# Rounding two weight matrices to ternary on VectorE instead of GpSimd, in a fused scan and feed-forward layer

## The chip, the core and the metric

The kernel runs on one core of a Trainium2 chip. The core has a matrix engine (TensorE, PE in the profile), VectorE (DVE), ScalarE (ACT), GpSimd (POOL) and SyncE (SP), which here issues nearly all DMAs. Each engine takes its instructions in order, and the engines wait for one another by semaphores. The metric is the time of one execution on the device, in microseconds (us); smaller is better.

## What is computed

The input X is 4 x 1024 x 256 in fp32. It is normalised once (`xn`); two branches read `xn`, and both are added to X. In short:

```python
xn = layernorm(x)
# branch 1: a gated scan over the 1024 positions
Z = layernorm(xn) * gamma + beta
A = sigmoid(Z @ Wa.T + ba);  P = cumprod(A, axis=1)
S = cumsum((Z @ Wb.T + bb) / (P + 1e-8), axis=1)
attn = (Z @ Wc.T + bc) * (P * (h0 + S)) + xn
# branch 2: a feed-forward layer with ternary weights
def ternary(w):
    scale = max(mean(abs(w)), 1e-8)
    return clip(round(w / scale), -1, 1)
ffn = gelu(xn @ ternary(W1).T + b1) @ ternary(W2).T + b2
out = x + attn + ffn
```

W1 is 1024 x 256 and W2 is 256 x 1024, both fp32.

## The kernel before

**Tiles and parts.** The four batches are four tiles `t` of 1024 positions. Rows are held with 128 positions on the partitions (eight groups of 256 columns), then turned so that features lie on the partitions. To keep fp32's precision with f16 matmuls, each operand is split into a high and a low f16 part: `x_hi` and `x_lo` from `xn`, `z_hi` and `z_lo` from the second norm `zn`, `g_hi` and `g_lo` from the gelu's output. ScalarE mostly makes the high parts and VectorE the low ones; GpSimd makes `g_lo` (`low_gelu`, L364), a `tensor_tensor` with both inputs in SBUF.

**Ternary weights.** ScalarE sums the magnitudes of W1 and W2 (L419), TensorE averages them over the partitions (L528), VectorE floors the mean and takes the reciprocal (`scale`, L787 to L791, semaphore `scale_ready`). GpSimd's `ternary` (L347 to L356) then rounds with three `tensor_scalar` instructions over 128 x 2048 fp32: times the reciprocal plus a large rounding constant, a min and max, minus the constant into f16. It counts up `w1_ternary` or `w2_ternary`, on which SP waits before it transposes the matrix by DMA into `w1T` (L278) or `w2T` (two transposes, L283). W2's rounding waits in GpSimd for `bias_ready` as well.

**Queues of tile 0.** The order on each engine is written out by hand.

- SP: loads, `x_hi`'s transpose, the load of x's tile 2, the wait for `w1_ternary` and W1's transpose (L277, L278), `x_lo`'s transpose (L279), the load of tile 3, the wait for `w2_ternary` and W2's transposes; then tile 1's `z_hi`, `z_lo` and `x` transposes.
- GpSimd: inverse roots (`norm_rsqrts`, L310) for tile 0, `high_first_x` (L343), W1's rounding, W2's rounding, and then for each tile the eight `low_gelu` (L364). Behind the fourth of tile 0 (f = 3) stand the inverse roots of tile 1 and its second norm `zn` (L323).
- VectorE: first norms `xn` (L715), the low weights `w_lo` (L743), `scale`, the decay scans (`keep`, L803), `low_x` (L758), `beta_dots` (L773) and `biases`, the two `term` (L813), then for e = 0, 1 `advance` (a scan, L823) and `read` (L830); behind that `statistics(1)` (`bn`, L691) and `moments(1)` (L695 to L711) of tile 1, on which the inverse roots of tile 1 wait; then tile 1's `xn`.
- TensorE: gate, input and read projections of tile 0 (`project`, L536, 12 matmuls for one of 128 features), the up blocks f = 0 to 7 (L603, 8 matmuls each; the first needs `w1T`, `x_hi`, `x_lo` and `term`; f = 2 and 3 need the two `read`), the down projection's high part (L618, needs `w2T`), and then tile 1's gates (`project_gates`, which needs tile 1's turned `z_hi` and `z_lo`), then the down projection's low part, which needs all eight `g_lo`. Tiles 1 to 3 follow in a similar order.
- ScalarE: gates, logs and sigmoids of tile 0, then gelus (L481) and the casts to `g_hi` (L465). In program order the cast of block f comes behind the gelu of block f + 1.

Of the kernel before, what the change touches and what calls it, by code (L numbers as in the profile page):

```python
# [6 lines left out]
ALU = mybir.AluOpType  # L7
# [17 lines left out]
ROUNDER = 1.5 * 2.0**23  # L25
# [4 lines left out]
def build(nc, X, Wa, ba, Wb, bb, Wc, bc, gamma, beta, h0, W1, b1, W2, b2, out):  # L30
# [18 lines left out]
    with ExitStack() as ctx:  # L49

        def sb(name, shape, dt=F32):
            return ctx.enter_context(nc.sbuf_tensor(name, shape, dt))
# [57 lines left out]
        per_scale = sb("per_scale", [P, 2])  # L110
# [8 lines left out]
        def flat(t, a, b):  # L119
            return t[:, a:b, :].rearrange("p a b -> p (a b)")  # L120

        w_proj = flat(gelu, 0, 2)[:, 0:NPROJ * D].rearrange("p (j d) -> p j d", d=D)
        w1_rows = flat(g_hi, 0, 4).bitcast(F32)
        w1_tern = flat(g_lo, 0, 2)
        magnitudes = flat(g_lo, 4, 6)
        w2_rows = flat(gate[1], 0, 2)
        w2_tern = flat(g_lo, 6, 8)
# [23 lines left out]
        bias_ready = sem("bias_ready")  # L151
# [3 lines left out]
        scale_ready = sem("scale_ready")  # L155
        w1_rounded = sem("w1_rounded")
        w1_ternary = sem("w1_ternary")
        w1_turned = sem("w1_turned")
        w2_rounded = sem("w2_rounded")
        w2_ternary = sem("w2_ternary")  # L160
# [66 lines left out]
        @block.sync  # L227
        def _(sp):
            n = SUBS // PIECES
            for i in range(PIECES):  # L230
                sp.dma_start(tile_rows(0, i * n, n).rearrange("p (s d) -> p s d", d=D),
                             x_rows[:, 0, i * n:(i + 1) * n, :]).then_inc(piece_loaded[i], 16)
            sp.wait_ge(piece_loaded[PIECES - 2], 16)
            sp.dma_start(w1_rows.rearrange("p (f d) -> p f d", d=D),
                         W1.rearrange("(f p) d -> p f d", p=P)).then_inc(w1_loaded, 16)
            for i, w in ((1, Wb), (2, Wc)):
                sp.dma_start(w_proj[:, i * KB:(i + 1) * KB, :],
                             w.rearrange("(k p) d -> p k d", p=P)).then_inc(proj_loaded[i], 16)
            sp.wait_ge(w1_loaded, 16)
            sp.dma_start(w2_rows.rearrange("p (k f) -> p k f", f=FF),  # L240
                         W2.rearrange("(k p) f -> p k f", p=P)).then_inc(w2_loaded, 16)

            def load_x(t):
                sp.dma_start(tile_rows(t, 0, SUBS).rearrange("p (s d) -> p s d", d=D),
                             x_rows[:, t]).then_inc(x_loaded[t], 16)

            def turn_z(t):
                for src, dst, made, turned in ((z_hi_rows, z_hi[t % 2], z_hi_made, z_hi_turned),
                                               (z_lo_rows, z_lo[t % 2], z_lo_made, z_lo_turned)):
                    sp.wait_ge(made, t)  # L250
                    if t >= 2:
                        sp.wait_ge(read_summed, KB * (t - 1))
                    sp.dma_start_transpose(dst[:].rearrange("p s k q -> p (s k) q"), src[:]).then_inc(turned, 16)

            def turn_x_part(t, src, dst, made, turned):
                if t >= 1:
                    sp.wait_ge(up_summed, FB * t)
                sp.wait_ge(made, t + 1)
                sp.dma_start_transpose(dst[:].rearrange("p s k q -> p (s k) q"), src[:]).then_inc(turned, 16)

            def turn_x_hi(t):
                turn_x_part(t, x_hi_rows, x_hi, x_hi_made, x_hi_turned)

            def turn_x_lo(t):
                turn_x_part(t, x_lo_rows, x_lo, x_lo_made, x_lo_turned)

            def store(t, i):
                sp.wait_ge(out_done, PAIRS * t + i + 1)
                sp.dma_start(out_rows[:, t, 2 * i:2 * i + 2, :],
                             tile_rows(t, 2 * i, 2).rearrange("p (s d) -> p s d", d=D)).then_inc(out_stored, 16)  # L270

            sp.wait_ge(proj_loaded[2], 16)
            load_x(1)
            turn_x_hi(0)
            sp.wait_ge(x_loaded[1], 16)
            load_x(2)
            sp.wait_ge(w1_ternary, 1)  # L277
            sp.dma_start_transpose(w1T[:].rearrange("p f k q -> p (f k) q"), w1_tern).then_inc(w1_turned, 16)  # L278
            turn_x_lo(0)  # L279
            load_x(3)  # L280
            sp.wait_ge(w2_ternary, 1)
            for k in range(KB):
                sp.dma_start_transpose(w2T[:, :, k * P:(k + 1) * P], w2_tern[:, k * FF:(k + 1) * FF]  # L283
                                       ).then_inc(w2_turned, 16)
            turn_z(1)
            turn_x_hi(1)
            turn_x_lo(1)
            for t in range(TILES):
                for i in range(PAIRS):
                    store(t, i)  # L290
                if t + 2 < TILES:
                    turn_z(t + 2)
                    turn_x_hi(t + 2)
                    turn_x_lo(t + 2)
            sp.wait_ge(out_stored, 16 * PAIRS * TILES)

        @block.gpsimd
        def _(pool):
# [45 lines left out]
                                                 minus_mean[:, 0, s:s + 1], scaled_rstd[:, s:s + 1], ALU.add, ALU.mult)  # L344
                mm.then_inc(x_hi_made, 1)

            def ternary(m, rows_of, tern, rounded, done):  # L347

                pool.wait_ge(scale_ready, m + 1)
                nc.gpsimd.tensor_scalar(rows_of, rows_of, per_scale[:, m:m + 1], ROUNDER,  # L350
                                        ALU.mult, ALU.add).then_inc(rounded, 1)
                pool.wait_ge(rounded, 1)
                nc.gpsimd.tensor_scalar(rows_of, rows_of, ROUNDER + 1.0, ROUNDER - 1.0,
                                        ALU.min, ALU.max).then_inc(rounded, 1)
                pool.wait_ge(rounded, 2)
                nc.gpsimd.tensor_scalar(tern, rows_of, -ROUNDER, 1.0, ALU.add, ALU.mult).then_inc(done, 1)  # L356

            def low_gelu(t, f):
                pool.wait_ge(g_hi_done, FB * t + f + 1)
                if t >= 1 and f == 0:  # L360
# [8 lines left out]
            norm_rsqrts(0, slice(HSUBS, SUBS), 8)  # L369
            pool.wait_ge(zn_done, SUBS)  # L370
            high_first_x()
            ternary(0, w1_rows, w1_tern, w1_rounded, w1_ternary)
            pool.wait_ge(bias_ready, 2)
            ternary(1, w2_rows, w2_tern, w2_rounded, w2_ternary)
            for t in range(TILES):
                for f in range(FB):
                    low_gelu(t, f)
# [303 lines left out]
        def _(dve):  # L681
            ALL = slice(0, SUBS)

            def statistics(t, s0=0, s1=SUBS):
                for s in range(s0, s1):
                    if t == 0:
                        if s % (SUBS // PIECES) == 0:
                            dve.wait_ge(piece_loaded[s // (SUBS // PIECES)], 16)
                    elif s == 0:
                        dve.wait_ge(x_loaded[t], 16)  # L690
                    nc.vector.bn_stats(bn[:, s, :], tile_rows(t, s, 1)).then_inc(bn_done, 1)  # L691
# [72 lines left out]
            def low_x(t):  # L764
                dve.wait_ge(xn_done, SUBS * t + SUBS)
                low_rows(x_lo_rows, x_hi_rows, xn, x_hi_made, t + 1, x_lo_turned, 16 * t, x_lo_made)

            def beta_dots(j0, j1):

                for j in range(j0, j1):  # L770
                    if j % KB == 0:
                        dve.wait_ge(proj_loaded[j // KB], 16)
                    nc.vector.scalar_tensor_tensor(beta_terms[:, j, :], w_proj[:, j, :], 1.0, beta_rows[:],  # L773
                                                   ALU.mult, ALU.mult,
                                                   accum_out=beta_sums[:, j:j + 1]).then_inc(beta_summed, 1)
# [11 lines left out]
            def scale(m, mean):  # L787
# [2 lines left out]
                dve.wait_ge(mean_floored, m + 1)  # L790
                nc.vector.reciprocal(per_scale[:, m:m + 1], scales[:, m:m + 1]).then_inc(scale_ready, 1)  # L791

            def place_zero(t):

                dve.wait_ge(gate_done, KB * t + 1)
                nc.vector.memset(gate_slot(t, 0)[:, 0:1], 0.0).then_inc(zero_placed, 1)
                dve.wait_ge(zero_placed, t + 1)
# [28 lines left out]
            def read(t, e):  # L826
                n = KB * t + e + 1
                dve.wait_ge(state_done, n)
                dve.wait_ge(read_summed, n)
                nc.vector.scalar_tensor_tensor(state[:, e, :], read_slot(t, e)[:],  # L830
                                               bias_scaled[:, 2 * KB + e:2 * KB + e + 1], state[:, e, :],
                                               ALU.add, ALU.mult).then_inc(read_done, 1)
# [31 lines left out]
            decay(0, 0)  # L864
            decay(0, 1)
            low_x(0)
            beta_dots(KB, NPROJ)
            biases(1, KB, NPROJ)
            nc.vector.tensor_scalar(state0_scaled[:], par[:, STATE0:STATE0 + KB], PROJ_SCALE, None,
# [4 lines left out]
            for e in range(KB):  # L874
                advance(0, e)
                read(0, e)
            statistics(1)
            moments(1, 2, 2 * SUBS)
            shifts(0)
# [50 lines left out]
```

## Time and profile before

| | us |
|---|---|
| median of 3 runs | 222.93 |
| lowest, highest | 221.52, 223.0 |
| the profiled execution | 223.4 |
| its span in the profile | 221.6 |

| engine | busy us | share of the span |
|---|---|---|
| TensorE matmul | 197.4 | 89% |
| GpSimd | 139.7 | 63% |
| VectorE | 138.7 | 63% |
| ScalarE | 137.9 | 62% |

A time in a row is counted from the span's start. Engines are named by the short names above; L364 is line 364 of the kernel. `out<-in` names what an instruction writes and reads, by the kernel's names, with buffer numbers left out; where several names share one memory the profile shows one of them. So W1's rounding shows as `g_hi<-g_hi` and `g_lo<-g_hi`, W2's as `gate<-gate` and `g_lo<-gate`. "x4" counts instructions. What stands in brackets behind a row is idle time of the engine ahead of it, and whose end ended it.

### The profile page before, as it was taken

To read this page: it belongs to the slowest core of one execution; us is meant where nothing else is said; L and a number is where in the kernel's file an instruction comes from. 1 tells how busy PE (TensorE), PEld (TensorE's weight loads), DVE (VectorE), ACT (ScalarE), POOL (GpSimd) and SP (SyncE) were. 2 spreads that over 40 slices of the span, in tenths; PEclk is the share of its full clock that TensorE was granted. 3 is DMA by queue.
4 is the path that set the end of the run, shared out by engine and by line. 5 is a ranking of instruction groups with operands and counts; after the bars stand their busy time and mean duration, and the time that the engine had idled before them with its cause. 6 is when DMAs were issued, how large, how long until landed. Compare 5 with 4: busy or idle time off the path is not lost.

```text
span 221.6 us, 3068 instructions
## 1 busy us (share of the span) xinstructions
PE 197.4 (89%) x1190; PEld 119.6 (54%) x1190; DVE 138.7 (63%) x215; ACT 137.9 (62%) x129; POOL 139.7 (63%) x117
## 2 busy tenths in 40 slices
PE   5779099769792899999999999999999999999994
PEld 4545044323491367444449884444489844445983
DVE  3798999993369966986996249667143316262022
ACT  2168338449973069989399865693998345648200
POOL 1676603987999999659839980399296005671900
PEclk9969979999999599999999999999999999999999
DMA  6789946540009904650063037500540220000014
GB/s 193 236 295 227 274 82 115 169 95 0 3 1 197 182 4 142 142 95 3 1 128 61 3 121 163 95 3 0 97 92 3 95 95 3 0 0 0 3 47 142
DMA packets 44197, 19.99 MB, mean 90 GB/s; under 512 B 33796, under 2 KB 43928, under 8 KB 44184
## 3 DMA queue, kind: packets, MB, share of 16 engines
q1 hardware_dynamic: 43728, 19.40, 36.3%
q10 hardware_dynamic: 456, 0.40, 0.6%
q8 instruction: 9, 0.15, 0.3%
q14 instruction: 4, 0.03, 0.1%
HBM read 7.22 MB, written 4.19 MB: 52 GB/s over the span
## 4 chain that ended last, share of the span: by engine, by line
PE 68%; DVE 13%; POOL 6%; issue 5%; DMA 4%; ACT 2%; SPq 0%; DVEq 0%
PE slot L536 24%; PE slot L618 22%; PE slot L603 19%; DVE state L823 3%; DVE xn L715 3%; PE slot L613 2%; DMA rows<-in_L_attn_X_dram 2%; POOL rsqrts L310 2%; DMA z_hi<-z_hi_rows 2%; POOL zn L323 2%; POOL g_lo L364 2%; DVE keep L803 1%; DVE x_lo_rows L758 1%; DVE w_lo L743 1%; ACT z_hi_rows L451 1%
## 5 line engine op out<-in xcount | busy, mean ns | idle before, releaser
L364 POOL TENSOR_TENSOR g_lo<-gelu,g_hi 128x1024 f16<-128x1024 f32 x32 | 77.6, 2449 | 49.3 <-ACT g_hi L465 49.3
L481 ACT ACTIVATE gelu<-slot,par 128x1024 f32<-128x1024 f32 x32 | 35.5, 1111 | 35.1 <-PE slot L603 35.0
L603 PE MATMUL slot<-x_hi,w1T 128*128 128x512 f16 x128 | 38.1, 379 | 4.1 <-DVE state L830 3.1
L603 PE MATMUL slot<-x_lo,w1T 128*128 128x512 f16 x128 | 38.1, 379 | 0.0
L536 PE MATMUL slot<-z_hi,w_hi 128*128 128x512 f16 x96 | 27.2, 406 | 10.7 <-DVE w_lo L743 5.3
L465 ACT CAST g_hi<-gelu 128x1024 f16<-128x1024 f32 x32 | 32.5, 1042 | 0.0
L838 DVE TENSOR_TENSOR rows<-slot,rows 128x512 f32<-128x512 f32 x16 | 10.9, 689 | 32.1 <-PE slot L618 32.1
L618 PE MATMUL slot<-w2T,g_hi 128*128 128x256 f16 x256 | 29.3, 273 | 0.0
L618 PE MATMUL slot<-w2T,g_lo 128*128 128x256 f16 x256 | 28.6, 273 | 0.0
L536 PE MATMUL slot<-z_hi,w_lo 128*128 128x512 f16 x96 | 26.9, 402 | 0.0
L618 PEld LDWEIGHTS slot<-w2T,g_lo 128*128 128x128 f16 x256 | 25.0, 98 | 3.1
L618 PEld LDWEIGHTS slot<-w2T,g_hi 128*128 128x128 f16 x256 | 25.1, 98 | 2.8
L536 PE MATMUL slot<-z_lo,w_hi 128*128 128x512 f16 x96 | 26.0, 391 | 0.0
L715 DVE TENSOR_SCALAR xn<-rows,minus_mean,rsqrts 128x256 f32<-128x256 f32 x32 | 19.5, 677 | 7.0 <-POOL rsqrts L310 7.0
L603 PEld LDWEIGHTS slot<-x_hi,w1T 128*128 128x128 f16 x128 | 12.2, 98 | 19.4 <-DVE state L830 4.1
L536 PEld LDWEIGHTS slot<-z_hi,w_hi 128*128 128x128 f16 x96 | 9.6, 103 | 22.9 <-issue 8.1
L603 PEld LDWEIGHTS slot<-x_lo,w1T 128*128 128x128 f16 x128 | 12.5, 98 | 15.1
L803 DVE TENSOR_TENSOR_SCAN keep<-gate,slot 128x1024 f32<-128x1024 f32 x8 | 18.0, 2278 | 0.7 <-ACT gate L434 0.3
L333 POOL TENSOR_SCALAR rows<-rows,shift,growth 128x256 f32<-128x256 f32 x32 | 17.4, 559 | 0.0
L536 PEld LDWEIGHTS slot<-z_hi,w_lo 128*128 128x128 f16 x96 | 9.9, 103 | 12.9 <-issue 2.8
L813 DVE SCALAR_TENSOR_TENSOR slot<-slot,bias_scaled,keep 128x1024 f32<-128x1024 f32 x6 | 7.7, 1292 | 14.4 <-PE slot L536 14.3
L536 PEld LDWEIGHTS slot<-z_lo,w_hi 128*128 128x128 f16 x96 | 9.7, 101 | 12.4 <-issue 1.9
(83 smaller groups left out, 244.7 us busy)
## 6 DMA issues: line engine op xcount, KB each, us to landing
out_dram<-rows SPq DMA_DIRECT2D x16, 256.0 KB, 2.1
rows<-in_L_attn_X_dram SPq DMA_DIRECT2D x3, 1024.0 KB, 6.1
rows<-in_L_attn_X_dram SPq DMA_DIRECT2D x4, 256.0 KB, 4.2
g_hi<-in_L_ffn_W_dram SPq DMA_DIRECT2D x1, 1024.0 KB, 5.7
gate<-in_L_ffn_W_dram SPq DMA_DIRECT2D x1, 1024.0 KB, 4.8
gelu<-in_L_attn_Wa_dram ACTq DMA_DIRECT2D x1, 256.0 KB, 4.3
gelu<-in_L_attn_Wb_dram SPq DMA_DIRECT2D x1, 256.0 KB, 6.0
gelu<-in_L_attn_Wc_dram SPq DMA_DIRECT2D x1, 256.0 KB, 6.0
```

The lines of the kernel that those rows point to most:

```text
L333: nc.gpsimd.tensor_scalar(r, r, shift[:, t, s:s + 1], growth[:, t, s:s + 1], ALU.add, ALU.mult).then_inc(residual_done, 1)
L364: nc.gpsimd.tensor_tensor(g_lo[:, f, :], gelu[:, f % G_BUFFERS, :], g_hi[:, f, :], ALU.subtract).then_inc(g_lo_done, 1)
L465: nc.scalar.copy(g_hi[:, f, :], gelu[:, f % G_BUFFERS, :]).then_inc(g_hi_done, 1)
L481: nc.scalar.activation(gelu[:, f % G_BUFFERS, :], up_slot(t, f)[:], ACT.Gelu, bias=par[:, B1 + f:B1 + f + 1], scale=1.0 / ROW_SCALE).then_ ...
L536: mm = nc.tensor.matmul(dst[:, c], w[:, k, j * P:(j + 1) * P], z[:, half_subs(half), k, :], start=(n == 0), stop=(n == len(passes) - 1))
L603: mm = nc.tensor.matmul(dst[:, c], w1T[:, f, k, :], xs[:, half_subs(half), k, :], start=(k == 0 and n == 0), stop=(k == KB - 1 and n == 1))
L618: return nc.tensor.matmul(pair_sums(s // 2)[:, s % 2 * D:(s % 2 + 1) * D], g[:, f, s * P:(s + 1) * P], w2T[:, f, :], start=False, stop=sto ...
L715: nc.vector.tensor_scalar(dst[:, s, :], tile_rows(t, s, 1), minus_mean[:, t, s:s + 1], rsqrts[:, t, which, s:s + 1], ALU.add, ALU.mult).th ...
L803: nc.vector.tensor_tensor_scan(keep[:, e, :], gate[t % 2][:, e, :], gate_slot(t, 0)[:, 0:1].broadcast_to([P, L]), 1.0, ALU.mult, ALU.add). ...
L813: nc.vector.scalar_tensor_tensor(dst, in_slot(t, e)[:], bias_scaled[:, KB + e:KB + e + 1], keep[:, e, :], ALU.add, ALU.mult).then_inc(term ...
L823: nc.vector.tensor_tensor_scan(state[:, e, :], gate[t % 2][:, e, :], src, state0_scaled[:, e:e + 1], ALU.mult, ALU.add).then_inc(state_don ...
L838: nc.vector.tensor_tensor(r, pair_sums(i), r, ALU.add).then_inc(out_done, 1)
```

## The change

`ternary` moves from GpSimd's program to VectorE's. W1's rounding is put behind `low_x(0)`, W2's behind the second `read` of tile 0 and ahead of `statistics(1)`. The last of the three instructions drops a multiplication by 1.0. On SP `x_lo`'s transpose moves ahead of the wait for `w1_ternary`. W2's wait for `bias_ready` falls away.

```diff
             sp.wait_ge(x_loaded[1], 16)
             load_x(2)
+            turn_x_lo(0)
             sp.wait_ge(w1_ternary, 1)
             sp.dma_start_transpose(w1T[:].rearrange("p f k q -> p (f k) q"), w1_tern).then_inc(w1_turned, 16)
-            turn_x_lo(0)
             load_x(3)
...
-            def ternary(m, rows_of, tern, rounded, done):
-
-                pool.wait_ge(scale_ready, m + 1)
-                nc.gpsimd.tensor_scalar(rows_of, rows_of, per_scale[:, m:m + 1], ROUNDER,
-                                        ALU.mult, ALU.add).then_inc(rounded, 1)
-                pool.wait_ge(rounded, 1)
-                nc.gpsimd.tensor_scalar(rows_of, rows_of, ROUNDER + 1.0, ROUNDER - 1.0,
-                                        ALU.min, ALU.max).then_inc(rounded, 1)
-                pool.wait_ge(rounded, 2)
-                nc.gpsimd.tensor_scalar(tern, rows_of, -ROUNDER, 1.0, ALU.add, ALU.mult).then_inc(done, 1)
...
             high_first_x()
-            ternary(0, w1_rows, w1_tern, w1_rounded, w1_ternary)
-            pool.wait_ge(bias_ready, 2)
-            ternary(1, w2_rows, w2_tern, w2_rounded, w2_ternary)
             for t in range(TILES):
...
+            def ternary(m, rows_of, tern, rounded, done):
+
+                dve.wait_ge(scale_ready, m + 1)
+                nc.vector.tensor_scalar(rows_of, rows_of, per_scale[:, m:m + 1], ROUNDER,
+                                        ALU.mult, ALU.add).then_inc(rounded, 1)
+                dve.wait_ge(rounded, 1)
+                nc.vector.tensor_scalar(rows_of, rows_of, ROUNDER + 1.0, ROUNDER - 1.0,
+                                        ALU.min, ALU.max).then_inc(rounded, 1)
+                dve.wait_ge(rounded, 2)
+                nc.vector.tensor_scalar(tern, rows_of, -ROUNDER, None, ALU.add).then_inc(done, 1)
...
             low_x(0)
+            ternary(0, w1_rows, w1_tern, w1_rounded, w1_ternary)
             beta_dots(KB, NPROJ)
...
                 advance(0, e)
                 read(0, e)
+            ternary(1, w2_rows, w2_tern, w2_rounded, w2_ternary)
             statistics(1)
```

## Rows read from the trace of the kernel before

**Rows 1.** Busy time by stretch: stretch, length, busy us (instructions) by engine, TensorE clock, DMA
```profile
core 0: us, PE busy (x) PEld busy (x) DVE busy (x) ACT busy (x) POOL busy (x), PEclk, DMA share, GB/s
27.30:29.00 1.70, 1.65 (x4) 0.59 (x5) 1.40 (x4) 0.00 (x0) 0.00 (x0) 0.50 1.28 230
...
68.00:72.50 4.50, 0.00 (x0) 0.00 (x0) 4.50 (x3) 0.71 (x1) 4.50 (x2) 0.85 1.13 211
...
87.00:218.00 131.00, 130.49 (x821) 80.66 (x819) 69.70 (x80) 87.62 (x81) 76.30 (x59) 1.00 0.25 57
```

**Rows 2.** The chain of waits that ended last, in order: start, us, what
```profile
34.53 1.39 DVE beta_terms L773 x8
...
43.81 2.60 DVE state L823
...
53.92 2.13 POOL g_lo L364
56.05 2.88 POOL rsqrts L310
...
65.63 4.42 DMA z_hi<-z_hi_rows
...
72.58 7.99 PE slot L536 x24
...
91.01 2.59 PE slot L536 x12
```

**Rows 3.** VectorE's timeline, norms and first scan: start, us, instruction, idle before
```profile
11.15 1.38 DVE L715 TENSOR_SCALAR zn<-rows,minus_mean,rsqrts 128x256 f32<-128x256 f32 x4 [0.57 <-POOL rsqrts L310]
...
19.63 6.35 DVE L715 TENSOR_SCALAR xn<-rows,minus_mean,rsqrts 128x256 f32<-128x256 f32 x4
...
38.81 3.77 DVE L823 TENSOR_TENSOR_SCAN state<-gate,state_scaled,state 128x1024 f32<-128x1024 f32 x1
```

**Rows 4.** GpSimd's timeline, W1's rounding: first and last of three
```profile
19.82 2.05 POOL L350 TENSOR_SCALAR g_hi<-g_hi,per_scale 128x2048 f32<-128x2048 f32 x1 [1.95 <-DVE per_scale L791]
...
23.93 1.90 POOL L356 TENSOR_SCALAR g_lo<-g_hi 128x2048 f16<-128x2048 f32 x1
```

**Rows 5.** VectorE's groups by line and shape: count, busy us, mean ns of one
```profile
L691 DVE BATCH_NORM_STATS2 bn<-rows 128x6 f32<-128x256 f32 x32 | 11.0, 412 | 1.7 <-DMA rows<-in_L_attn_X_dram 1.7
...
L830 DVE SCALAR_TENSOR_TENSOR state<-slot,bias_scaled,state 128x1024 f32<-128x1024 f32 x8 | 10.3, 1284 | 5.9 <-PE slot L536 5.7
...
L715 DVE TENSOR_SCALAR zn<-rows,minus_mean,rsqrts 128x256 f32<-128x256 f32 x8 | 2.8, 409 | 0.6 <-POOL rsqrts L310 0.6
...
L750 DVE SCALAR_TENSOR_TENSOR z_lo<-slot,z_hi 128x1024 f16<-128x1024 f32 x2 | 2.4, 1223 | 0.0
```

**Rows 6.** TensorE's timeline, first input projection of tile 0
```profile
27.35 1.89 PE L536 MATMUL slot<-z_hi,w_hi 128*128 128x512 f16 x4 [5.30 <-DVE w_lo L743]
```

**Rows 7.** DMA issues: count, us to landing
```profile
w1T<-g_lo SPq DMA_TRANSPOSE x1, 5.2
```

**Rows 8.** The page's costliest groups, ScalarE's two: count, busy us, mean ns
```profile
L481 ACT ACTIVATE gelu<-slot,par 128x1024 f32<-128x1024 f32 x32 | 35.5, 1111 | 35.1 <-PE slot L603 35.0
...
L465 ACT CAST g_hi<-gelu 128x1024 f16<-128x1024 f32 x32 | 32.5, 1042 | 0.0
```

**Rows 9.** VectorE's timeline, statistics and moments, and behind them
```profile
47.64 2.70 DVE L691 BATCH_NORM_STATS2 bn<-rows 128x6 f32<-128x256 f32 x8
...
51.23 0.17 DVE L711 SCALAR_TENSOR_TENSOR with_eps<-with_eps,var 128x8 f32<-128x8 f32 x1
...
67.85 4.21 DVE L758 SCALAR_TENSOR_TENSOR x_lo_rows<-xn,x_hi_rows 128x2048 f16<-128x2048 f32 x1
...
74.72 1.44 DVE L695 TENSOR_TENSOR halves<-bn 128x8 f32<-128x8 f32 x1
```

**Rows 10.** GpSimd's timeline, low parts of tile 0's gelu
```profile
44.90 3.43 POOL L364 TENSOR_TENSOR g_lo<-gelu,g_hi 128x1024 f16<-128x1024 f32 x1 [0.64 <-ACT g_hi L465]
...
63.63 12.49 POOL L364 TENSOR_TENSOR g_lo<-gelu,g_hi 128x1024 f16<-128x1024 f32 x4
...
65.73 4.18 POOL L364 TENSOR_TENSOR g_lo<-gelu,g_hi 128x1024 f16<-128x1024 f32 x1
```

## The prediction

> **What bounds the kernel now.** I read three views: TensorE's busy time by stretch, then the chain of waits, then the timelines of the engines that the chain passes through.
>
> From 87 us on TensorE works 130.49 of 131 us [rows 1]. What the change touches lies ahead of that, so I look for the last point at which TensorE has nothing to do. The chain gives it: tile 1's gate projections start at 72.58, released through the turned z rows [rows 2]. These come from the second norm's chain, in order: GpSimd's low part of gelu block 3 (from 53.92), the inverse roots (`rsqrts`, from 56.05), GpSimd's eight `zn`, ScalarE's high part, the transposes (from 65.63). Everything behind 72.58 is TensorE's own work, so **the time moves by what the start of the inverse roots at 56.05 moves**. They need two things: block 3's low part, ahead of them in GpSimd's queue, and VectorE's moments of tile 1.
>
> **The first move: W1.** Four `xn` norms take 6.35 us at 19.63 where four like `zn` take 1.38 [rows 3]: 4.97 us too long. In that stretch GpSimd runs W1's three roundings, the first from 19.82, the last to 25.83 [rows 4]; one `xn` gets through between two of them. With W1 gone from GpSimd there is nothing to wait for until its first low part, and VectorE comes to the end of `x_lo` at 34.53 - 4.97 = 29.6 [rows 2]. The same holds for the scan at 38.81, 3.77 us beside W2's rounding where its twin takes 2.60 [rows 2, 3]: another 1.17 us off.
>
> **What the roundings cost on VectorE.** Before has no 128x2048 `tensor_scalar` there, so I build it from four shapes [rows 5]. `z_lo` (1024 columns, no pointer scalar) takes 1223 ns and `bn` (256) 412, so a column costs 811/768 = 1.056 ns and an instruction 142. The same width with one pointer scalar takes 1284, so a pointer costs 61. The norm has 256 columns and two pointers: at one column per 1.056 ns it would take 142 + 270 + 122 = 534 ns, at twice that rate 399. It takes 409. I take the double rate for fp32 `tensor_scalar` from SBUF to SBUF: 142 + 1081 = 1.22 us, 1.28 with the pointer; three, with 0.05 us allowed for each of the two waits between them (an estimate: on GpSimd the three fill 19.82 to 25.83 with gaps of that order), make **3.8 us for each matrix**. The other end, full-length columns, is 142 + 2163 a piece: 7.1 us. The multiply by 1.0 that is dropped changes no column count; I cost it at nothing.
>
> W1's rounding then runs from 29.6 to 33.4, with GpSimd idle. Everything behind it on VectorE (beta sums, terms, scans, reads) shifts by -4.97 + 3.8 = -1.2 us, behind the scan by -2.3. The second read, behind which tile 1's statistics start at 47.64 now [rows 9], ends at 45.3: there W2's rounding begins.
>
> **SP's queue.** The low part of x is now transposed first, at 29.6, which it could be because W1 no longer blocks VectorE. W1's transpose goes at 33.4 and not at 25.86; nobody but the third load of x (wanted a whole tile later) and W2's transposes queue behind it. It lands 5.2 us after its issue now [rows 7]: 38.6 then. TensorE's twelve-matmul projections take 2.59 us each [rows 2], and the first of four, started at 27.35 by `w_lo` [rows 6], starts 4.97 us earlier, at 22.4: they end at 32.8, and TensorE then idles over 5 us, until W1 is turned. It may come back slow: at 27.35, after 5.30 idle us, four matmuls took 1.89 us and not a third of 2.59, and the clock granted was 0.50, the 1.2 GHz level [rows 1, 6]. The first up block (8 matmuls, 1.73 us at full clock by the 2.59 for 12) then takes up to 3.45. Two up blocks, block 1's gelu (1.11) and block 0's cast (1.04) [rows 8] put the first low part's input at 45.9 to 47.7 with a slow clock (one block slow, or both), 44.2 with a full one (38.6 + 3.45 + 2.15).
>
> **The second move: W2.** Off GpSimd it gains nothing: the first low part already waits 0.64 us for its input, not for W2 [rows 10]. On VectorE it meets the low parts. What happens when the two engines want the same access is in the rows [rows 9, 10]: GpSimd's low part from 44.90 takes 3.43 us while the scan runs, where 2.13 is usual [rows 2]; the one from 65.73 takes 4.18, as long as `z_lo` and itself one behind the other; `x_lo` from 67.85 takes 4.21 while that low part ends, and the next low part waits for `x_lo`. They alternate strictly, one whole instruction each. A norm is held likewise by a `tensor_scalar` on GpSimd [rows 3, 4], so W2's three will be. With low parts at 2.1 and roundings at 1.25:
>
> - first rounding 45.3 to 46.6; low 0 to 48.7; second rounding to 49.95; low 1 to 52.0; third to 53.2; low 2 to 55.3; low 3 to 57.4.
> - W2 is rounded at 53.2, its transposes land by 58.4 at W1's 5.2 us. The down projection's high part waits for them; it is hidden by the idle stretch that it now leaves ahead of the gates (nothing runs from 68 to 72.5 [rows 1]), which grows with the gates' delay.
> - Tile 1's statistics, behind W2, run 53.2 to 55.9 (2.70) and are not held up (`bn` at 47.64 ran beside a low part at its usual pace). But the first of the moments, with two inputs in SBUF, is held: at 74.72 it took 1.44 us, until the run of low parts from 63.63 was through [rows 9, 10]. So it waits for 57.4, and the moments' 1.06 us (50.34 to 51.40) follow: **58.5 against 56.05, +2.4 us**.
>
> Other orders of the first two instructions give nearly the same. If low 0's input is later than 46.6, two roundings pass first, low 3 ends at 57.5, and the moments at 58.5. If low 0 is first, at 45.3, the third rounding ends at 55.2, statistics and moments at 59.0: +3.0. With the full clock low 0 runs from 44.2, the third rounding ends at 54.2, the moments at 58.0: +1.9.
>
> Behind the inverse roots nothing changes its order: `zn` beside `xn`, the cast, the transposes, and TensorE full from there. Against the profiled execution's 223.4 us the sum is 225.8; that execution lay 0.5 above the median of the runs, 222.93, so I put the median after at **225.3 us**.
>
> A rule pulls the other way. The Trainium skill (GPSIMD Engine Reference, section Engine selection) tells to put elementwise work on VectorE and not on GpSimd, though it calls GpSimd's one-input operations roughly line rate. The trace agrees on the single instruction (1.25 us, built above, against 1.90 to 2.05). Were that all, the 2.3 us that VectorE gains would reach the end: 220.6.
>
> **Rivals.**
>
> *W2's rounding passes beside the low parts (not slower).* If roundings and low parts did not exclude each other, the rounding would end at 49.1 and the statistics at 51.8, the four low parts would run from 45.9 to 54.3 and the moments to 55.4: -0.7 us, 222.2. With the full clock (low parts from 44.2 to 52.6, moments to 53.7) all 2.3 us are kept: 220.6. It decides if the three roundings keep 1.25 us next to a busy GpSimd. For it: the port rows are of scans and two-input instructions. Against it: the `xn` norms, `tensor_scalar` too, were held by GpSimd for its whole instruction, three times running. The Trainium skill (SBUF — State Buffer, section Who interferes with whom) has the lock held for the full instruction by fast one-input operations too, which gives the forecast and not this rival; the `xn` rows agree. Chance 0.13.
>
> *VectorE takes 7.1 us for each matrix.* W1 ends at 36.7, the second read at 48.6, W2 at 55.7, statistics 58.4, moments 59.5: +3.4, 226.3. If such roundings also alternate with low parts (2.35 and 2.1 us), the third ends at 59.8, low 3 at 63.9, the moments at 65.0: +8.9, 231.8. The 409 ns of the norm speak against both. Chances 0.05 and 0.03.
>
> *W1's transpose becomes the bound.* W1's rows are rounded 7.6 us later than now, behind x's low part in the queue. The price starts when low 0's input is later than 49.1, the end of three undisturbed roundings; with a slow clock that is a landing after 40, some 6.6 us from issue. One us beyond costs about one: 226 to 227. Both transposes are in flight together for 0.8 us, and the next load of x follows; but 5.2 was measured beside a load too. Chance 0.10.
>
> *Forecast:* alternation, +1.9 to +3.0, 224.8 to 225.9. Chance 0.69.
>
> **How the numbers follow.** This kernel's runs lie 0.7% apart, so about 1% (2.2 us) is what a measurement can tell from no change. The range leaves out the lower part of the first rival and the dear end of the second (2 in 10 with the runs' scatter, 1.5 us): 222.2 to 227.2. The likeliest case alone, with half that scatter, is 223.7 to 226.7. Slower by over 1% (above 225.2): half of the forecast's 0.69, and nearly all of 0.05, 0.03 and 0.10: 0.52. Faster by over 1% (under 220.7): the full-clock corner of the first rival, 0.04. Within 1%: 0.44.
>
> **What the profile after would show.** Four `xn` in 1.4 us near 19.6. W1's roundings 1.2 to 1.3 us each from 29.6 (wrong if 2.3). TensorE idle from about 32.8 to 38. The second read's end near 45.3. W2's roundings at 1.2, 3.3 and 3.3 us, between low parts; all 1.2 would prove the first rival. The inverse roots at 58.5 (58 to 59), the gate projections at 75.0. The forecast is wrong if the inverse roots start before 56, or if TensorE waits for anything else at the gates.

## The result

| | us |
|---|---|
| before, median of 7 runs (lowest to highest) | 222.42 (221.42 to 223.0) |
| after, median of 7 runs (lowest to highest) | 224.04 (223.31 to 224.9) |
| ratio after to before, 95% interval | 1.0079 (1.0047 to 1.0111) |
| profiled execution after, and its span | 223.68, 221.9 |

The change makes the kernel 0.8% slower, some 1.7 us. The forecast was +2.4 us on the median, 225.3.

Busy time by stretch in the profile after (columns as in [rows 1]):

```profile
core 0: us, PE busy (x) PEld busy (x) DVE busy (x) ACT busy (x) POOL busy (x), PEclk, DMA share, GB/s
31.60:36.60 5.00, 0.30 (x2) 0.00 (x0) 4.90 (x15) 0.61 (x1) 0.00 (x0) 0.74 0.81 153
36.60:40.00 3.40, 3.31 (x8) 1.19 (x9) 3.37 (x3) 0.00 (x0) 0.00 (x0) 0.50 0.84 280
64.80:72.70 7.90, 0.00 (x0) 0.00 (x0) 6.85 (x4) 4.10 (x3) 7.90 (x3) 0.71 0.81 152
...
88.00:218.00 130.00, 129.49 (x812) 79.82 (x810) 69.50 (x80) 86.92 (x80) 75.46 (x57) 1.00 0.25 57
```

As before, TensorE is full from 88 us on, and the last stretch in which it does nothing lies ahead of tile 1's gates. It has become longer: nothing runs from 64.8 to 72.7 where it was 68 to 72.5 [rows 1]. A second idle stretch, 31.9 to 36.7, is the wait for W1's transpose; from 36.6 to 40 the up blocks behind it run at a granted clock of 0.50, the 1.2 GHz level.

The chain that ended last, after (start, us, what):

```profile
14.50 2.75 PE slot L522 x12
...
43.84 1.21 DVE gate L782
45.05 0.02 issue
45.07 3.05 DVE gate L785
48.12 0.02 issue
48.14 3.03 DVE g_lo L788
51.18 2.63 DVE bn L677 x8
53.81 0.02 issue
53.83 1.45 DVE halves L681
...
56.22 2.90 POOL rsqrts L310
...
65.84 4.41 DMA z_hi<-z_hi_rows
...
72.74 8.10 PE slot L522 x24
```

Before, the chain came to the inverse roots through GpSimd's low parts [rows 2]; now it comes through W2's three roundings (L782 to L788, which show as `gate` and `g_lo`), the statistics and the moments on VectorE. The second and third rounding take 3 us each, and the first of the moments 1.45.

GpSimd's low parts of blocks 0 to 2 in the same stretch:

```profile
44.50 2.52 POOL L353 TENSOR_TENSOR g_lo<-gelu,g_hi 128x1024 f16<-128x1024 f32 x1 [26.82 <-ACT g_hi L451]
...
46.99 3.10 POOL L353 TENSOR_TENSOR g_lo<-gelu,g_hi 128x1024 f16<-128x1024 f32 x1
...
50.05 3.11 POOL L353 TENSOR_TENSOR g_lo<-gelu,g_hi 128x1024 f16<-128x1024 f32 x1
```

Read the two lists together: the low part issued at 44.50 ends at 47.0, the rounding issued at 45.07 ends at 48.1, the low part issued at 46.99 at 50.1, the rounding issued at 48.14 at 51.2. One whole instruction each, in turn. VectorE's groups show the price beside the same instruction undisturbed, on W1 (columns as in [rows 5]):

```profile
L785 DVE TENSOR_SCALAR gate<-gate 128x2048 f32<-128x2048 f32 x1 | 3.0, 3039 | 0.0
L788 DVE TENSOR_SCALAR g_lo<-gate 128x2048 f16<-128x2048 f32 x1 | 3.0, 3033 | 0.0
L782 DVE TENSOR_SCALAR g_hi<-g_hi,per_scale 128x2048 f32<-128x2048 f32 x1 | 1.3, 1279 | 0.0
...
L785 DVE TENSOR_SCALAR g_hi<-g_hi 128x2048 f32<-128x2048 f32 x1 | 1.2, 1228 | 0.0
L788 DVE TENSOR_SCALAR g_lo<-g_hi 128x2048 f16<-128x2048 f32 x1 | 1.2, 1227 | 0.0
```

**How the profiles are compared below.** The spans of the two profiles differ by only 0.3 us, because the profile before had a late start: its first twelve gate projections took 3.65 us where after took 2.75, a difference ahead of everything that the change touches. VectorE's first `scales` shows it:

```profile
19.36 0.16 DVE L789 TENSOR_SCALAR scales<-slot 128x1 f32<-128x1 f32 x1 [1.03 <-PE slot L528]
```

It is at 18.27 in the profile after. I therefore count from the first `scales` to the start of tile 1's inverse roots and call that the **distance**: 56.05 - 19.36 = 36.69 before, 56.22 - 18.27 = 37.95 after, **+1.26 us**. The last term that scatters is the 24 gate matmuls behind the idle stretch, 7.99 us before and 8.10 after, between 6.78 and 8.18 in all profiles below; at full clock they take 5.18. Behind the inverse roots all else is the same in the twelve profiles: 16.5 to 16.6 us from the inverse roots to the gates, and 141.0 to 141.1 us from the end of the 24 gate matmuls to the end of the span. So spans differ only by the start, the distance and these matmuls.

### The profile page after: what moved, and what is told of

The parts are those of the page before. It is cut to its first block, busy times and chain, and to the rows that moved or that the text cites. A ratio compares the mean times of both kernels' runs of the same rounds, so it can differ in the third digit from the quotient of the medians.

```text
span 221.9 us, 3067 instructions
## 1 busy us (share of the span) xinstructions
PE 197.1 (89%) x1190; PEld 119.3 (54%) x1190; DVE 144.2 (65%) x221; ACT 137.7 (62%) x129; POOL 127.2 (57%) x111
## 3 DMA queue, kind: packets, MB, share of 16 engines
q1 hardware_dynamic: 43728, 19.40, 36.6%
## 4 chain that ended last, share of the span: by engine, by line
PE 66%; DVE 17%; issue 5%; DMA 4%; POOL 4%; ACT 2%; SPq 0%; POOLq 0%
PE slot L522 24%; PE slot L604 22%; PE slot L589 18%; PE slot L599 2%; DMA rows<-in_L_attn_X_dram 2%; DVE state L820 2%; POOL rsqrts L310 2%; DMA z_hi<-z_hi_rows 2%; POOL zn L323 2%; DVE bn L677 2%; DVE g_lo L788 1%; DVE gate L785 1%; DVE keep L800 1%; DVE x_lo_rows L744 1%; DVE w_lo L729 1%
## 5 line engine op out<-in xcount | busy, mean ns | idle before, releaser
L353 POOL TENSOR_TENSOR g_lo<-gelu,g_hi 128x1024 f16<-128x1024 f32 x32 | 78.6, 2480 | 74.2 <-ACT g_hi L451 74.2
L467 ACT ACTIVATE gelu<-slot,par 128x1024 f32<-128x1024 f32 x32 | 35.5, 1112 | 37.7 <-PE slot L589 37.7
L589 PE MATMUL slot<-x_hi,w1T 128*128 128x512 f16 x128 | 39.4, 390 | 5.9 <-DVE state L810 4.8
L589 PE MATMUL slot<-x_lo,w1T 128*128 128x512 f16 x128 | 39.0, 387 | 0.0
L522 PE MATMUL slot<-z_hi,w_hi 128*128 128x512 f16 x96 | 26.1, 392 | 9.4 <-issue 8.0
L522 PE MATMUL slot<-z_hi,w_lo 128*128 128x512 f16 x96 | 25.8, 389 | 0.0
L701 DVE TENSOR_SCALAR xn<-rows,minus_mean,rsqrts 128x256 f32<-128x256 f32 x32 | 14.5, 521 | 2.5 <-POOL rsqrts L310 2.5
```

The costliest lines, as they stand in the source:

```text
L353: nc.gpsimd.tensor_tensor(g_lo[:, f, :], gelu[:, f % G_BUFFERS, :], g_hi[:, f, :], ALU.subtract).then_inc(g_lo_done, 1)
L467: nc.scalar.activation(gelu[:, f % G_BUFFERS, :], up_slot(t, f)[:], ACT.Gelu, bias=par[:, B1 + f:B1 + f + 1], scale=1.0 / ROW_SCALE).then_ ...
L522: mm = nc.tensor.matmul(dst[:, c], w[:, k, j * P:(j + 1) * P], z[:, half_subs(half), k, :], start=(n == 0), stop=(n == len(passes) - 1))
L589: mm = nc.tensor.matmul(dst[:, c], w1T[:, f, k, :], xs[:, half_subs(half), k, :], start=(k == 0 and n == 0), stop=(k == KB - 1 and n == 1))
L701: nc.vector.tensor_scalar(dst[:, s, :], tile_rows(t, s, 1), minus_mean[:, t, s:s + 1], rsqrts[:, t, which, s:s + 1], ALU.add, ALU.mult).th ...
```

## The experiments

All edits are to the changed kernel, apart from the second profile of before. Ratios are to the kernel before on the same chip.

| kernel | W1 rounded on | W2 rounded on | first scales | inverse roots | distance | ratio (95%) |
|---|---|---|---|---|---|---|
| before | GpSimd | GpSimd | 19.36 | 56.05 | 36.69 | 1 |
| before_again | GpSimd | GpSimd | 20.25 | 56.99 | 36.74 | one execution |
| after | VectorE | VectorE | 18.27 | 56.22 | 37.95 | 1.0079 (1.0047 to 1.0111) |
| after_again | VectorE | VectorE | 18.76 | 56.68 | 37.92 | one execution |
| e1_w1_only | VectorE | GpSimd | 20.16 | 55.63 | 35.47 | 0.9983 (0.9951 to 1.0015) |
| e1_again | VectorE | GpSimd | 18.30 | 53.92 | 35.62 | 0.9963 (0.9937 to 0.999) |
| e2_w2_only | GpSimd | VectorE | 18.41 | 57.06 | 38.65 | 1.0082 (1.0053 to 1.011) |
| e3_w2_behind_w1 | VectorE | VectorE, earlier | 18.49 | 56.67 | 38.18 | 1.0083 (1.0051 to 1.0116) |
| e4_w2_gpsimd_early | VectorE | GpSimd, earlier | 18.37 | 53.31 | 34.94 | 0.9963 (0.9934 to 0.9991) |
| e5_w2_pieces | VectorE | VectorE, 12 pieces | 18.59 | 60.40 | 41.81 | 1.0119 (1.0062 to 1.0176), see below |
| e5_again | VectorE | VectorE, 12 pieces | 18.33 | 59.95 | 41.62 | 1.0235 (1.0202 to 1.0269) |
| e6_w1_at_scale | VectorE, earlier | GpSimd, earlier | 18.70 | 53.33 | 34.63 | 0.9914 (0.9884 to 0.9943) |

### The same two kernels again

> The kernel before, unchanged, for a second profile: where the profiled executions differ among themselves. If the first profile's start was late for a slow TensorE clock in the first gate projections, this one may have the first scales near 18.3 and not 19.36, and then a time near 221.6; the distance from the first scales to the inverse roots stays at 36.7.

> The changed kernel, unchanged, for a second profile. The distance from the first scales to the inverse roots stays within 0.5 us of 37.95 and W2's second and third roundings take 3.0 us again; the start and the stretch at the slow clock ahead of the gates may differ.

Measured: 223.2 and 223.64 us. The start before was late again (20.25, not the 18.3 I had thought possible), and both profiled executions of before lie above its median. The distances repeat within 0.05 us, 36.74 and 37.92, and W2's second and third roundings again take 3.04 us each. The distance is what the change moves; start and gate matmuls scatter around it: `e1_w1_only` and its repeat, the same kernel, start at 20.16 and 18.30.

### One half of the change at a time

W1 alone (W2 goes back to GpSimd with its wait):

```diff
             high_first_x()
+            pool.wait_ge(bias_ready, 2)
+            pool_ternary(1, w2_rows, w2_tern, w2_rounded, w2_ternary)
...
-            ternary(1, w2_rows, w2_tern, w2_rounded, w2_ternary)
             statistics(1)
```

> W1 on VectorE as in the changed kernel, W2 back on GpSimd behind bias_ready. The distance from the first scales on VectorE to tile 1's inverse roots on GpSimd is 36.69 us before and 37.94 after. Theory (W2's three roundings alternate with the low parts of the gelu, and the moments behind them are held until the last one): without W2 on VectorE the scans are held again for about 2 us, but the low parts run free: distance about 35.8, time about 0.9 us below before, ratio 0.996. Rival (W1's transpose, 7 us later and behind x's low part, is what costs): nothing of that is undone, ratio stays at 1.005 or above, distance 37.9 or above.

> W1 on VectorE alone once more: its distance is 1.2 us shorter than before (35.47 against 36.69 and 36.74) but its ratio was 0.998 and not 0.994. If scatter of the start and of the clock made the difference, the ratio now is 0.993 to 0.997; if the move costs something that the distance does not see, it is 0.998 again, and this profile should show a second scale or a first up block later than the first profile did.

W2 alone (W1 goes back to GpSimd, SP's order as before):

```diff
             high_first_x()
+            pool_ternary(0, w1_rows, w1_tern, w1_rounded, w1_ternary)
...
             low_x(0)
-            ternary(0, w1_rows, w1_tern, w1_rounded, w1_ternary)
```

> W1 back on GpSimd, with SP's order as before; W2 on VectorE behind the second read. Theory: the xn norms are held again, the two scans are not (1.7 us gained), and W2's roundings alternate with the low parts: distance about 38.7, 2 us above before, ratio 1.009. Rival (W1's late transpose costs): W1 is as early as before and the scans are free, so ratio 0.99 to 1.00, distance about 35.

W1 alone shortens the distance by 1.1 to 1.3 us. The first timing, 0.998, didn't show it clear of no change; the second, 0.9963, does, and in its profile the second scale (2.9 us behind the first) and the first up block (18.4 us behind it) lie where they lay in the first profile, within 0.15 us. By the distance alone the ratio would be 0.9945; both timings gained less. W2 alone lengthens the distance by 1.96 us and the time by 0.8%, as much as the whole change. (The two distances don't add up to the whole, -1.2 and +2.0 against +1.3; why was not followed up.) Its profile has the alternation with W1 out of play:

```profile
45.02 2.13 DVE L794 TENSOR_SCALAR gate<-gate,per_scale 128x2048 f32<-128x2048 f32 x1
47.18 3.04 DVE L797 TENSOR_SCALAR gate<-gate 128x2048 f32<-128x2048 f32 x1
50.25 3.04 DVE L800 TENSOR_SCALAR g_lo<-gate 128x2048 f16<-128x2048 f32 x1
```

Here low 0 was first, at 43.93, and so the first rounding waited too. The rival, W1's late transpose, falls: with W1 late and W2 on GpSimd (e1) the kernel is not slower, and with W1 as early as before (e2) the loss is all there.

### Whole instructions in turn, or shared columns

```diff
-            ternary(1, w2_rows, w2_tern, w2_rounded, w2_ternary)
+            ternary_pieces(1, w2_rows, w2_tern, w2_rounded, w2_ternary)   # 4 x 512 columns for each of the three
```

> The changed kernel with each of W2's three roundings cut into four instructions of 512 columns: the same columns, nine instructions more. Theory (the engines take turns, one whole instruction each, however short): each piece of some 0.4 us that meets a low part costs a whole low part, so by the time that block 3's low part is through about five of the twelve pieces are done, and the other seven, the statistics and the moments come behind it: inverse roots about 41.6 us behind the first scales (after: 37.95), ratio to before 1.020 to 1.025. Rival (the two engines share the access by columns, or only VectorE's own time counts): nine fixed costs of 0.14 us at most are added, distance 38 to 39.3, ratio 1.008 to 1.014.

> W2's roundings in twelve pieces once more, for more executions: the first four lay between 224.32 and 227.96. Turn by whole instruction: distance 41.8 as in the first profile, 5.1 us above before, median near 227. Shared by columns: 38 to 39.3, median 224 to 225.5. In the first profile the distance was 41.81, so the profile is expected to repeat it.

The first four executions lay between 224.32 and 227.96 us, median 227.1; the ratio of 1.0119 in the table is of two of them, 226.28 and 224.32. The repeat, with six executions from 226.35 to 228.59, gave a median of 227.5 and a ratio of 1.0235. VectorE's timeline in the first profile (of the execution of 227.96), first a piece that met no low part, then one that did, and the three groups of four:

```profile
44.60 0.48 DVE L796 TENSOR_SCALAR gate<-gate,per_scale 128x512 f32<-128x512 f32 x1
...
48.06 2.35 DVE L801 TENSOR_SCALAR gate<-gate 128x512 f32<-128x512 f32 x1
...
44.60 3.54 DVE L796 TENSOR_SCALAR gate<-gate,per_scale 128x512 f32<-128x512 f32 x4
48.06 7.23 DVE L801 TENSOR_SCALAR gate<-gate 128x512 f32<-128x512 f32 x4
55.22 1.42 DVE L806 TENSOR_SCALAR g_lo<-gate 128x512 f16<-128x512 f32 x4
```

The same columns in shorter instructions take longer: a quarter-length rounding that stands behind a low part takes 2.35 us instead of 0.48 or less, four pieces of which three are held take 7.23, and once the low parts are through, four pieces take 1.42. The profile of the repeat (226.85 us) has the same, with three held pieces in the first rounding (7.29 for the four), one in the second, and again 1.42 for the last four:

```profile
51.49 2.35 DVE L801 TENSOR_SCALAR gate<-gate 128x512 f32<-128x512 f32 x1
```

Sharing by columns would have ended at a distance of 39.3 at most; it was 41.8 and 41.6. The Trainium skill (SBUF — State Buffer, section Who interferes with whom) has the pair of access ports that VectorE and GpSimd share held for a whole instruction by whichever comes first; the pieces agree.

### The same work where GpSimd is idle

```diff
             ternary(0, w1_rows, w1_tern, w1_rounded, w1_ternary)
+            ternary(1, w2_rows, w2_tern, w2_rounded, w2_ternary)
             beta_dots(KB, NPROJ)
...
-            ternary(1, w2_rows, w2_tern, w2_rounded, w2_ternary)
             statistics(1)
```

> The changed kernel with W2's three roundings moved up to directly behind W1's on VectorE, where GpSimd has no work: the same instructions on the same engine, no alternation. Theory: the six take 1.2 to 1.3 us each, the second read ends 3.7 us later than after (near 47.5 from the same start), block 3's low part and the inverse roots 0.7 us earlier than after: distance about 37.2, ratio 1.002. Rival (only VectorE's 3.7 us of extra work count, wherever they stand ahead of the statistics): as after, ratio 1.008, distance 37.9.

```profile
33.01 1.28 DVE L782 TENSOR_SCALAR gate<-gate,per_scale 128x2048 f32<-128x2048 f32 x1
34.33 1.23 DVE L785 TENSOR_SCALAR gate<-gate 128x2048 f32<-128x2048 f32 x1
35.59 1.23 DVE L788 TENSOR_SCALAR g_lo<-gate 128x2048 f16<-128x2048 f32 x1
...
47.05 1.28 DVE L827 SCALAR_TENSOR_TENSOR state<-slot,bias_scaled,state 128x1024 f32<-128x1024 f32 x1
```

A miss, and an instructive one. The alternation is gone as expected, every rounding is undisturbed, and the kernel is as slow as after: 1.0083, distance 38.18 and not 37.2. The 3.7 us now lie on the way to the second read (its end is 29.8 us behind the first scales, 25.6 after), which releases up block 3 and with it block 3's low part, ahead of the inverse roots. 0.55 us of the miss is the second scale, which came later in this execution (`w_lo` waited for ScalarE's `w_hi`). The rest is a slip in the expectation: from the second read's end to the inverse roots it is 8.3 us before and 8.3 here, so a second read 3.8 us later than after's 25.6 gives a distance of 37.7 and not 37.2. So alternation decides how W2's rounding comes through to the end in the changed kernel; the loss as such is that VectorE does 3.7 us more on the way to the inverse roots, and an undisturbed place on that way saves only the 0.3 us between 37.95 and 37.6 (38.18 less the 0.55), which the ratio doesn't show.

### W2 off VectorE and out of everyone's way

```diff
             high_first_x()
+            pool_ternary(1, w2_rows, w2_tern, w2_rounded, w2_ternary)  # waits for bias_ready ahead of its third instruction
...
-            ternary(1, w2_rows, w2_tern, w2_rounded, w2_ternary)
             statistics(1)
```

> W1 on VectorE as after; W2 on GpSimd, but its first two roundings as soon as the scale is there (beside decay scans that read PSUM) and only the third behind bias_ready (beside terms that read PSUM). Theory: neither matrix then meets an instruction with which it must alternate; the second read ends as early as after (25.5 us behind the first scales) and the low parts run free from there: inverse roots 34.3 us behind the first scales, 2.4 us ahead of before, ratio 0.989. Rival (W1's late transpose is the cost): block 0's gelu comes no earlier than after, ratio at or above 1.005.

The distance is 34.94, 3.0 us less than after and 1.75 less than before; the ratio 0.9963, better than before, less than the 0.989 that I expected. The second read does end early, 25.6 us behind the first scales, and the decay scans beside W2's first two roundings take 4.46 us for two, as after without them. What was missed: the low parts run without a gap from 44.29, and the moments' small instructions must get in between them. Three of the eight are held, the third of them a `tensor_scalar` with one tensor input, and the inverse roots wait 0.58 us for the moments behind the last low part:

```profile
46.60 1.94 DVE L694 TENSOR_TENSOR halves<-bn 128x8 f32<-128x8 f32 x1
...
48.55 2.10 DVE L696 TENSOR_TENSOR halves<-bn 128x8 f32<-128x8 f32 x1
...
50.65 2.10 DVE L701 TENSOR_SCALAR minus_mean<-halves 128x8 f32<-128x8 f32 x1
```

The last low part ends 34.4 us behind the first scales, so these 0.58 us are what the expected 34.3 lacks. The distance alone would give a ratio of 0.992, and the 0.9 us from there to 0.9963 stay open. The next kernel moves W1's rounding as well, and puts SP's order back to that of before (W1's transpose ahead of `x_lo`'s):

```diff
             scale(0, slot[3][:, 0:1])
+            ternary(0, w1_rows, w1_tern, w1_rounded, w1_ternary)
...
             low_x(0)
-            ternary(0, w1_rows, w1_tern, w1_rounded, w1_ternary)
```

> The early kernel for W2 (W2 on GpSimd, two roundings early, the third behind bias_ready), with W1's rounding moved up on VectorE from behind x's low part to directly behind the first scales, and SP's order as before. W1 is turned before TensorE wants it. Theory: the first low part then waits for the second scan and no longer for W1's transpose; inverse roots 33.9 us behind the first scales against 34.94, ratio 0.991 to 0.993. Rival (TensorE now idles 4 us ahead of the input projections, comes back at the slow clock, and the up blocks are as late): distance 34.9, ratio 0.996.

The time, 220.72 us against 222.46, ratio 0.9914, is what was expected, and faster than both kernels. The distance, 34.63, is not as short as expected (33.9). Its chain of waits:

```profile
47.28 1.32 DVE halves L694
...
48.93 2.03 DVE var L704
50.96 0.02 issue
50.98 2.07 DVE with_eps L707
...
53.33 2.91 POOL rsqrts L310
```

TensorE now waits 4.18 us ahead of the input projections (till 25.57), then runs into the up blocks without a stop, but no earlier: the first starts at 38.57, 19.9 us behind the first scales (18.4 in e4), as the rival had it, and the low parts at 44.36, 25.7 us behind the first scales (25.9 in e4). The moments are on the chain: `var` and the instruction behind it (`with_eps`, with one tensor input) take 2 us each where they need 0.17, since a low part goes ahead of each. Why the time gained more against e4 than the 0.3 us of the distance was not separated; the intervals of the two ratios overlap.

## Why the prediction was right, and which terms were off

In the steps' order, with the times from the first `scales` where the start matters (19.36 in the rows, 18.27 after):

- **TensorE is full behind the gates, and the inverse roots set the gates.** Right. From the inverse roots to the gates' start it is 16.53 us before and 16.52 after.
- **W1 off GpSimd frees the norms.** Right: four `xn` in 1.36 us for 6.35, and W1's rounding begins 10.25 us behind the first scales (10.24 forecast).

```profile
18.55 1.36 DVE L701 TENSOR_SCALAR xn<-rows,minus_mean,rsqrts 128x256 f32<-128x256 f32 x4
```

- **3.8 us for each matrix at the double rate.** Right: 1.28, 1.23, 1.23 with gaps of 0.03, 3.8 from 28.52 to 32.3. The rival of 7.1 us is out.
- **W1's transpose and TensorE's idle stretch.** The landing was 4.3 us behind the issue, 5.2 was taken; TensorE was idle for 4.8 us (over 5 forecast) and came back at 1.2 GHz, as said. Low 0 could start at 44.50, a little earlier than the slow clock's 45.9 to 47.7 (26.2 against 26.5 to 28.3 from the first scales), but behind the first rounding as in the first order listed. It cost nothing: the chain that ended last stays on VectorE through this stretch.
- **The second read.** Forecast 25.9 us behind the first scales, measured 25.6. The mis-sized term is the scan: I took the twin's 2.60 as undisturbed [rows 2], but its first part ran beside W2's last rounding on GpSimd. Undisturbed, both scans take 2.34. W2's last rounding before (till 44.27, where the twin starts at 43.81), and the first scan after:

```profile
40.52 3.75 POOL L356 TENSOR_SCALAR g_lo<-gate 128x2048 f16<-128x2048 f32 x1
```

```profile
36.60 2.34 DVE L820 TENSOR_TENSOR_SCAN state<-gate,state_scaled,state 128x1024 f32<-128x1024 f32 x1
```

- **Alternation.** Right in kind, and shown (1.28, 3.04, 3.03, in turn with low parts). The pair was mis-sized: 2.1 + 1.25 = 3.35 forecast, 3.05 measured: one that stands waiting is through 1.1 us (rounding, 47.0 to 48.1) or 2.0 us (low part, 48.1 to 50.1) after its turn comes. From the first rounding's start to the end of low 3 it was 11.5 us for 12.1.
- **Moments held.** Right: 1.45 us for the first one, and then 0.9 to the inverse roots.
- **The sum.** +2.4 forecast, +1.26 in the distance. The earlier second read accounts for 0.4, the alternation for 0.6, the moments for 0.1. The measured time moved by 0.8%, 1.0 to 2.5 us by the interval: the distance lies in it, towards the low end, and what start and gate matmuls add to it in the median was not separated. That the time comes nearer to +2.4 than the distance does is luck as far as is known. Of the 1.3 us between 225.3 and the measured 224.04, 0.5 is the median of before, 222.93 by three executions and 222.42 by seven.
- **The rivals.** W2 beside the low parts without holding up: out by the 3.04. W1's transpose as the bound: out by e1 and e2.
- **The chances.** Slower by over 1% had 0.52 and within 1% 0.44: the forecast lay on that border, and the terms above put the result on the other side of it.

The rule that pulled the other way, to put elementwise work on VectorE and not on GpSimd, is from the Trainium skill (GPSIMD Engine Reference, section Engine selection). It holds here for the instruction (1.23 us on VectorE, 1.90 on GpSimd) and not for the kernel: the faster engine was the one on the way to the end.

## What to carry to other kernels

Ask of a moved instruction not how fast its new engine is, but what that engine was about to release: VectorE's undisturbed 3.7 us cost nearly as much as its alternating ones, and GpSimd's slower roundings lengthened nothing once they stood beside scans and terms that read PSUM (4.46 and 2.48 us for two, as after without them). Do one half of a two-part change alone: here one half gained 0.2 to 0.4% and the other lost 0.8%. Where VectorE and GpSimd must take turns at SBUF count turns, not columns: each instruction, even one of 512 or 8 columns, can cost one whole instruction of the other engine.

## What the runs showed of the hardware

- Splitting makes it worse: a `tensor_scalar` of 512 columns next to low parts took 2.35 us where 0.48 at most is needed.
- A 128x8 instruction can wait 2 us, with two tensor inputs (`var` 2.03 for 0.17) or with one (`with_eps` 2.07 for 0.17), and a chain of such instructions can pay it again and again: three of the eight in e4 (1.94, 2.10, 2.10) and three in e6 (1.32, 2.03, 2.07).
- `bn` statistics, with one SBUF input, ran at 2.70 us for eight beside low parts, before and after.
- An fp32 `tensor_scalar` of 2048 columns took 1227 ns with f16 output and 1228 with fp32 output; a pointer scalar added some 50 ns (1279).
